# A depthwise convolution moved from VectorE to TensorE, as nine fp32 products with diagonal matrices

**Trace summary.** The page is one execution under the profiler, slowest core; times in us unless marked ns, Lnnn a source line. Parts: engine busy times, 40 slices in busy tenths (PEclk is TensorE's granted clock), DMA queues, the critical chain, the costliest instruction groups (busy, mean ns, idle before and its releaser), DMA issues.

```text
span 302.7 us, 4169 instructions; the slowest of 8 cores (300.1 to 302.7 us)
## 1 busy us (share of the span) xinstructions
PE 214.0 (71%) x1426; PEld 162.0 (54%) x1426; DVE 265.4 (88%) x478; ACT 165.9 (55%) x298; POOL 194.9 (64%) x160
## 2 busy tenths in 40 slices
PE   0651667775979679767797797399497987395961
PEld 0331445654867568645585575376376664272650
DVE  3989999899999967796977899969999899949995
ACT  0344664995999676501208795429547674236710
POOL 3076857848888789992928685819817782716521
PEclk9995895976999799997899999779979997778895
DMA  7953000000000000000000000000100001000003
GB/s 145 245 193 128 0 1 2 0 0 3 0 2 1 0 3 0 2 0 0 2 0 0 3 0 0 2 0 0 69 4 1 0 34 38 0 1 2 0 10 129
DMA packets 4104, 7.72 MB, mean 25 GB/s; under 512 B 498, under 2 KB 2548, under 8 KB 3828
## 3 DMA queue, kind: packets, MB, share of 16 engines
q1 hardware_dynamic: 3216, 5.61, 5.8%
q10 hardware_dynamic: 868, 1.86, 2.4%
HBM read 5.36 MB, written 2.10 MB: 25 GB/s over the span
## 4 chain that ended last, share of the span: by engine, by line
DVE 50%; issue 20%; POOL 17%; PE 9%; ACT 3%; POOLq 0%; DVEq 0%
DVE conv L997 6%; POOL late L854 4%; DVE e_keys L1177 4%; DVE sm L1051 4%; DVE y L1213 3%; DVE late L1187 3%; DVE stA L1005 3%; POOL k_lo L821 3%; DVE mx L1031 2%; DVE k_lo L1047 2%; POOL e_keys L815 2%; DVE x_hi L1023 2%; DVE y L1206 2%; PE psP L428 2%; DVE stB L1148 2%
## 5 line engine op out<-in xcount | busy, mean ns | idle before, releaser
L438 PE MATMUL psM<-w2T,x_lo 128*128 128x256 f16 x128 | 34.8, 304 | 15.7 <-DVE e_keys L1177 15.7
L253 PE MATMUL psP<-proj,conv 128*128 128x256 f32 x64 | 25.5, 540 | 26.3 <-DVE conv L997 23.5
L854 POOL TENSOR_TENSOR late<-late,e_keys 128x512 f32<-128x512 f32 x23 | 33.5, 1458 | 7.6 <-ACT e_keys L672 5.6
L1177 DVE SCALAR_TENSOR_TENSOR e_keys<-late,g2c,x_lo 128x512 f16<-128x512 f32 x32 | 38.2, 1194 | 0.1
L659 ACT ACTIVATE late<-psP,b1c,gelu_scale 128x512 f32<-128x512 f32 x32 | 24.8, 774 | 24.2 <-PE psP L428 23.8
L438 PE MATMUL psM<-w2T,e_keys 128*128 128x256 f16 x128 | 34.9, 304 | 0.0
L997 DVE SCALAR_TENSOR_TENSOR conv<-xpad,cols,conv 128x512 f32<-128x512 f32 (+1 forms) x40 | 33.2, 829 | 1.1
L253 PEld LDWEIGHTS psP<-proj,conv 128*128 128x128 f32 x64 | 15.9, 275 | 30.2 <-DVE conv L997 18.1
L438 PEld LDWEIGHTS psM<-w2T,x_lo 128*128 128x128 f16 x128 | 14.0, 109 | 23.7 <-DVE e_keys L1177 14.7
L815 POOL TENSOR_TENSOR e_keys<-e_keys,rs 128x512 f32<-128x512 f32 x16 | 19.8, 1258 | 5.5 <-DVE rs L1058 5.5
L1187 DVE TENSOR_TENSOR late<-late 128x512 f32<-128x512 f32 x24 | 23.1, 961 | 0.0
(11 more groups left out here) (177 smaller groups left out, 675.1 us busy)
## 6 DMA issues: line engine op xcount, KB each, us to landing
late<-in_w SPq DMA_DIRECT2D x2, 1024.0 KB, 7.9
out<-y SPq DMA_DIRECT2D x6, 256.0 KB, 2.1
xpad<-in_x SPq DMA_DIRECT2D x3, 264.0 KB, 12.1
late<-in_wqk ACTq DMA_DIRECT2D x1, 512.0 KB, 11.5
out<-y SPq DMA_DIRECT2D x4, 128.0 KB, 1.7
bc<-in_bc ACTq DMA_DIRECT2D x1, 384.0 KB, 11.5
late<-in_last ACTq DMA_DIRECT2D x1, 384.0 KB, 13.9
xpad<-in_x SPq DMA_DIRECT2D x1, 330.0 KB, 3.9
```

The lines of the kernel that those rows point to most:

```text
L253: mm(psP[j][:, u * D:(u + 1) * D], conv[:, a // 2 % 2, token:token + P], proj[:, j, :], start=(u == 0), stop=False, skip_group_check=True)
L438: ins = mm(psM[t // 2][:, (t % 2) * D:(t % 2 + 1) * D], ga[:, c % HB, t * P:(t + 1) * P], w2T[:, c, :], start=(c == 0 and t % 2 == 0 and g ...
L854: tt(s12[:, 1, :], s12[:, 1, :], sq[:, c % SB, :], ALU.add).then_inc(S["sum_done"], 1)
L1177: stt(g_lo[:, c % HB, :], g[:, c % GB, :], g2c[:, c:c + 1], g_hi[:, c % HB, :], ALU.mult, ALU.subtract).then_inc(S["glo_done"], 1)
```

**Timings so far.**

- time, median of 3 runs: 310.79 us (302.96 to 311.65)
- span of the profiled execution, slowest core: 302.7 us
- spans of the eight cores: 300.1 to 302.7 us
- busy: PE / DVE / ACT / POOL: 214.0 / 265.4 / 165.9 / 194.9 us
- chain that ended last: DVE 50%, issue 20%, POOL 17%, PE 9%, ACT 3%
- DVE in that chain, conv line L997: 6% of the span
- granted TensorE clock, 60 to 70 / 70 to 80 / 80 to 90 us: 0.83 / 0.66 / 1.00

**Reference program.**

```
y = depthwise_conv3x3(x) + conv_b                # 64 channels, 64x64 pixels, SAME padding
h = gelu(y @ proj_w.T + proj_b)                  # 256 features a token
h = h * rsqrt(mean(h*h) + 1e-4) * norm_w
z = layernorm(h)
q, k = softmax per head of z@Wq + bq and z@Wk + bk ; v = z@Wv + bv   # 16 heads
h = h + ((q @ (k^T v)) / (q . sum k) + q) @ Wo + bo
h = h + ternary_ffn(layernorm(h))                # 256 -> 1024 -> 256, gelu
```

**Change tried.** The nine multiply-adds leave VectorE. VectorE builds nine 128x128 diagonal matrices from the taps at the start (in space of `q_all` that is unused until later). TensorE multiplies shifted windows of `xpad` with them, nine fp32 products into one PSUM bank (`psM[1]`, and `psK[0]` for the second half of the first pair); ScalarE copies the bank to `conv` and adds the bias. To free the bank, both halves of the key-token sums now share `psM[0]`, and are taken out by one instruction.

```diff
--- before.py
+++ after.py
@@ -143,6 +143,7 @@
         sq = e_flat[:, 0:SB * TOK].rearrange("p (k n) -> p k n", n=TOK)
         g_lo = e_flat[:, SB * TOK:2 * SB * TOK].bitcast(F16)[:, 0:HB * TOK].rearrange("p (k n) -> p k n", n=TOK)
         res = [y[:, k, :, :] for k in range(2)]
+        diag = q_all[:].rearrange("p k d -> p (k d)")[:, 0:9 * P].rearrange("p (k c) -> p k c", k=9)
         rden = sb("rden", [P, T, KH, HH])
         stB = sb("stB", [P, T, 6])
         mvB = sb("mvB", [P, T, 2])
@@ -202,6 +203,10 @@
         def vector_high(m, c):
 
             return m == GB_ - 1 and c >= 3 and c % 2 == 1
+
+        def taps_bank(group):
+
+            return psK[0] if group == 1 else psM[1]
 
         STORED = ("stored_even", "stored_odd")
 
@@ -244,9 +249,27 @@
             def _(pe):
                 mm, tr = nc.tensor.matmul, nc.tensor.transpose
 
+                def convolve(pair, taps, group=None):
+
+                    if pair >= ROUNDS:
+                        return
+                    rows = 2 * GR if group is None else GR
+                    at = (group or 0) * GR
+                    for k in taps:
+                        dy, dx = divmod(k, 3)
+                        first = 2 * GR * pair + dy + at
+                        if k == 0:
+                            if group != 1:
+                                pe.wait_ge(S[f"x_in{last_load(pair)}"], 16)
+                                need(pe, S["conv_done"], pair + 1 if pair else 0)
+                        ins = mm(taps_bank(group)[:, at * W:(at + rows) * W].rearrange("p (r w) -> p r w", w=W), diag[:, k, :],
+                                 xpad[:, first:first + rows, dx:dx + W], start=(k == 0), stop=(k == 8), skip_group_check=True)
+                    if k == 8:
+                        ins.then_inc(S["taps_done"], 1)
+
                 def project(a, j):
 
-                    pe.wait_ge(S["conv_step"], 9 * (a + 1 if a < 2 else a // 2 + 2))
+                    pe.wait_ge(S["conv_done"], a + 1 if a < 2 else a // 2 + 2)
                     need(pe, S["ssq_done"], 2 * (a - 1) + j + 1)
                     for u in range(2):
                         token = (2 * (a % 2) + u) * P
@@ -299,8 +322,8 @@
                             pe.wait_ge(S[low], count)
                         for t in range(T):
                             for h in range(KH):
-                                ins = mm(psM[h][:, 0:D], ka[:, a % KR, t, h * P:(h + 1) * P], xa[:, a % XR, t, :],
-                                         start=(a == 0 and n == 0 and t == 0), stop=(a == GA - 1 and n == 2 and t == T - 1), skip_group_check=True)
+                                ins = mm(psM[0][:, h * D:(h + 1) * D], ka[:, a % KR, t, h * P:(h + 1) * P], xa[:, a % XR, t, :],
+                                         start=(a == 0 and n == 0 and t == 0 and h == 0), stop=(a == GA - 1 and n == 2 and t == T - 1), skip_group_check=True)
                     ins.then_inc(S["m_done"], 1)
 
                 def add_abs():
@@ -459,9 +482,13 @@
                     if i == 1:
                         ins.then_inc(S["st_done"], 1)
 
+                pe.wait_ge(S["diag_ready"], 1)
+                convolve(0, range(9), 0)
+                convolve(0, range(9), 1)
                 pe.wait_ge(S["proj_in"], 16)
                 pe.wait_ge(S["consts"], 1)
                 for a in range(GA):
+                    convolve(a // 2 + 1, range(5) if a % 2 == 0 else range(5, 9))
                     project(a, 0)
                     project(a, 1)
                     if a == 3:
@@ -578,6 +605,14 @@
             def _(act):
                 fn = nc.scalar.activation
 
+                def take_conv(pair, group=None):
+                    if pair >= ROUNDS:
+                        return
+                    act.wait_ge(S["taps_done"], (group or 0) + 1 if pair == 0 else pair + 2)
+                    need(act, S["proj_done"], 4 * (pair - 2) + 4)
+                    part = slice(0, 4 * P) if group is None else slice(group * 2 * P, (group + 1) * 2 * P)
+                    fn(conv[:, pair % 2, part], taps_bank(group)[:, part], ACT.Identity, bias=cols[:, CONVB:CONVB + 1]).then_inc(S["conv_done"], 1)
+
                 def gelu_y(a, j):
                     act.wait_ge(S["proj_done"], 2 * a + j + 1)
                     need(act, S["z_done"], 2 * (a - 2) + j + 1)
@@ -680,6 +715,9 @@
                 act.dma_start(wv[:], wv_in).then_inc(S["wvo_in"], 16)
                 act.dma_start(wo[:], wo_in).then_inc(S["wvo_in"], 16)
 
+                act.wait_ge(S["cols_in"], 16)
+                take_conv(0, 0)
+                take_conv(0, 1)
                 for a in range(GA):
                     if a == 2:
                         norm_z(a - 1)
@@ -693,6 +731,8 @@
                         high_keys(a - 5)
                     if a >= 1 and a != 2:
                         norm_z(a - 1)
+                    if a % 2 == 1:
+                        take_conv(a // 2 + 1)
                     if a == 0:
                         act.wait_ge(S["wqk_centred"], 2)
                         fn(wqk_hi[:], wqk_n, ACT.Copy, scale=WS).then_inc(S["wqk_high"], 1)
@@ -978,24 +1018,6 @@
                     ins.then_inc(S["prep_step"], 1)
                     dve.wait_ge(S["prep_step"], steps[0])
 
-                def convolve(pair, k, group=None):
-
-                    if pair >= ROUNDS:
-                        return
-                    dy, dx = divmod(k, 3)
-                    rows = 2 * GR if group is None else GR
-                    first = 2 * GR * pair + dy + (group or 0) * GR
-                    done = 9 * (group if pair == 0 else pair + 1)
-                    win = xpad[:, first:first + rows, dx:dx + W]
-                    acc = conv[:, pair % 2, :].rearrange("p (r w) -> p r w", w=W)[:, (group or 0) * GR:(group or 0) * GR + rows, :]
-                    if k == 0:
-                        dve.wait_ge(S[f"x_in{last_load(pair)}"], 16)
-                        need(dve, S["proj_done"], 4 * (pair - 2) + 4)
-                        ts(acc, win, cols[:, TAPS:TAPS + 1], cols[:, CONVB:CONVB + 1], ALU.mult, ALU.add).then_inc(S["conv_step"], 1)
-                    else:
-                        dve.wait_ge(S["conv_step"], done + k)
-                        stt(acc, win, cols[:, TAPS + k:TAPS + k + 1], acc, ALU.mult, ALU.add).then_inc(S["conv_step"], 1)
-
                 def stats_z(a):
 
                     for t in range(T):
@@ -1108,8 +1130,7 @@
                 def take_m():
 
                     dve.wait_ge(S["m_done"], GA)
-                    for h in range(KH):
-                        ins = ts(m_sb[:, h, :], psM[h][:, 0:D], 1.0 / XS, None, ALU.mult)
+                    ins = ts(m_sb, psM[0][:].rearrange("p (h c) -> p h c", h=KH), 1.0 / XS, None, ALU.mult)
                     ins.then_inc(S["m_out"], 1)
 
                 def heads_only():
@@ -1213,9 +1234,10 @@
                     stt(res[m % 2][:, t, :], g2w_bc[:], smF[:, 5, t:t + 1], res[m % 2][:, t, :], ALU.mult, ALU.add).then_inc(S["fin_done"], 1)
 
                 dve.wait_ge(S["cols_in"], 16)
+                dve.wait_ge(S["consts"], 1)
                 for k in range(9):
-                    convolve(0, k, 0)
-                dve.wait_ge(S["consts"], 1)
+                    ins = ts(diag[:, k, :], ident[:], cols[:, TAPS + k:TAPS + k + 1], None, ALU.mult)
+                ins.then_inc(S["diag_ready"], 1)
                 for part in (0, 32):
                     nc.vector.memset(unit_rows[part:part + 1, :], 1.0 / BROW)
 
@@ -1224,8 +1246,6 @@
                 ts(proj_bias[0:1, :], brow[0:1, :], BROW, None, ALU.mult)
                 step(ts(proj_bias[32:33, :], brow[32:33, :], BROW, None, ALU.mult))
                 stt(proj_bias[32:33, :], brow[32:33, :], BROW, proj_bias[32:33, :], ALU.mult, ALU.subtract).then_inc(S["biases"], 1)
-                for k in range(9):
-                    convolve(0, k, 1)
                 copy(ident16[:], ident[:])
 
                 def split_weights():
@@ -1235,20 +1255,14 @@
                     ts(g2c[:], cols[:, G2:G2 + NC], XS, None, ALU.mult)
 
                 for a in range(GA):
-                    pair = a // 2 + 1
-                    tap = 5 * (a % 2)
-                    convolve(pair, tap)
                     if a >= 5:
                         head_sums(a - 5)
-                    convolve(pair, tap + 1)
                     if a >= 5:
                         invert_sums(a - 5)
                     if a >= 6:
                         low_keys_out(a - 6)
-                    convolve(pair, tap + 2)
                     if a >= 3:
                         top(a - 3, 0)
-                    convolve(pair, tap + 3)
                     if a >= 3:
                         shift(a - 3, 0)
                         top(a - 3, 1)
@@ -1259,8 +1273,6 @@
                     elif a >= 3:
                         high_x(a - 1)
                         shift(a - 3, 1)
-                    if a % 2 == 0:
```

(3 more changed lines are left out.)

**After the run.** Slower: a run takes 4.6% more time than it did.

| | before | after |
|---|---|---|
| time, median | 310.79 us (302.96 to 311.65) | 317.82 us (317.2 to 322.23) |
| ratio after / before | | 1.0462, 95% interval 1.0403 to 1.0521: slower |
| span of the profiled execution, slowest core | 302.7 us | 315.5 us |

Each side has executions in which one die runs at a lower clock; the ratio leaves those out and compares about 303 to 304 us with about 317 to 318 us. It is 4.6 per cent, some 14 us.

What follows compares the result with a forecast made beforehand. VectorE was taken to pace roughly the first 75 us; after the change, a loop through the tap bank delays projections 13 to 20 us, of which about 6 stay: 303 + 6 = 309 us, between 299 and 317.

Steps and rivals of the forecast that it cites:

- The loop: First stage: ScalarE empties the tap bank only after the normalisation, so projections 2 to 6 start 13 to 20 us later.
- VectorE's backlog: Near step 6, VectorE reads tokens at 85 us, projected at 71; unburdened, it leaves about 6 us of the delay.
- the sign: Whole kernel: slower, 309 us against 303; slower by over 2% given 0.45, within 2% 0.33.
- the opening: Before the first projection: diagonals, two groups of nine half taps, five taps of pair 1; about 22 us instead of 9.6.
- The other side: TensorE without breaks keeps full clock, late projections hide in VectorE's backlog: 295 us; faster by over 2% 0.22.
- The belief that VectorE's convolution paced the stage: Roughly first 75 us: VectorE almost always busy, TensorE waits; the change removes 25.4 + 3.4 and 7.8 us from VectorE.

**Why the prediction was wrong.**

- **Main cause of the outcome.** A pair's nine products (taps) share one PSUM bank, and ScalarE empties it at the end of its odd steps, behind gelu, squares and a normalisation, 7.6, 9.1 and 10.0 us after the last tap. TensorE therefore stands 6.21, 4.20 and 5.07 us before it can go on, and then starts at half clock (7.38 us for five taps instead of 4.37). With the emptying moved to the head of the odd steps, and nothing else, the kernel takes 1.0012 times the time of before (0.9989 to 1.0036) instead of 1.0462: the whole loss is in that order.

- **The loop was foreseen, and so was its size at the front.** The prediction said that the first projection would move from 9.6 to about 22 us, and projections 2 to 6 by 13 to 20 us. Measured: the first starts at 22.03 us, steps 2, 3, 4, 5 and 6 at 43.55, 50.10, 67.48, 76.59 and 87.51 us, against 28.97, 36.72, 48.45, 56.49 and 71.38 before: 14.6, 13.4, 19.0, 20.1 and 16.1 us later. One part of the mechanism was narrower than said: the prediction had ScalarE's emptying wait for GpSimd's power, and that wait (1.19 us, up to 33.38 us) shows ahead of the first emptying only. The other two came late by their place in ScalarE's list.

- **The step that failed: how much of the delay VectorE's backlog absorbs.** The prediction kept 6 us of a delay of 13 to 20 (303 + 6 = 309 us), because VectorE took statistics of step 6 near 85 us though the tokens were projected from 71, and read that as a backlog that an unburdened VectorE would work off. Measured: 13.58 us stay to the end of the key stage. So the sign was right and the size less than half. These lines are VectorE's last tap, the first maxima of step 3's logits and the statistics of step 6 before, and a wait and the same statistics after:

```profile
70.38 0.94 DVE L997 SCALAR_TENSOR_TENSOR conv<-xpad,cols,conv 128x512 f32<-128x512 f32 x1
...
81.52 0.68 DVE L1031 TENSOR_REDUCE mx<-psK 128x32 f32<-128x512 f32 x1
...
84.81 0.73 DVE L1005 BATCH_NORM_STATS2 stA<-z_own 128x6 f32<-128x256 f32 x2
```

```profile
86.92 0.69 DVE L1045 CAST x_hi<-xn 128x1020 f16<-128x1020 f32 x1 [3.08 <-ACT xn L634]
...
99.39 0.74 DVE L1027 BATCH_NORM_STATS2 stA<-z_own 128x6 f32<-128x256 f32 x2
```

  From the projection's start it is 13.4 us before (71.38 to 84.81) and 11.9 after (87.51 to 99.39): the unburdened VectorE caught up 1.5 us of 16. The last tap ended at 71.3 us, so none of those 13.4 us was convolution that the change could take away. What looked like a backlog could not be done earlier, as other engines feed it. Up to 81.52 us it is the rest of step 5's list and softmax work of earlier steps; after the change that list stood 3.08 us, up to 86.92, for ScalarE's normalised tokens. From there on VectorE's list has the maxima and the shift of step 3's logits ahead of these statistics, and TensorE's list has those logits behind the projection of step 6. The wait table of the stage (16 to 125 us) after the change fits this (in us: total, times, longest):

```profile
DVE stA L1027 <- POOL z_own L816: 27.5, 3, 17.2
...
DVE mx L1053 <- PE psK L312: 13.6, 3, 9.1
...
DVE x_hi L1045 <- ACT xn L634: 11.5, 5, 3.7
```

  VectorE waits for TensorE's logits, for GpSimd and for ScalarE, all fed by the late projections (17.2 of the 27.5 us are one wait in the opening, for the tokens of step 0). The kernel with the emptying moved to the head of the odd steps shows it without the delay: step 6 is projected from 71.54 us, as in the old kernel, VectorE has no taps, and still its statistics come at 87.71, 16.2 us behind the projection, with a wait of 3.65 us for ScalarE's normalised tokens on the way, up to 76.00. In the old kernel with eight of the nine taps left out the distance is 15.0 us (57.62 to 72.64 us on core 0). In neither kernel does an unburdened VectorE come closer to the projection than the 13.4 us of the old one. The lines of the first of these two kernels:

```profile
76.00 0.69 DVE L1045 CAST x_hi<-xn 128x1020 f16<-128x1020 f32 x1 [3.65 <-ACT xn L634]
...
87.71 0.73 DVE L1027 BATCH_NORM_STATS2 stA<-z_own 128x6 f32<-128x256 f32 x2
```

  An engine that is released from one load does not bring time back when the rest of its list is fed by the delayed one.

- **The other side.** TensorE without breaks at the full clock, with 8 us gained, did not come about: the granted clock was 0.60 from 30 to 40 us and 0.69 from 60 to 70. With the waits filled by idle products the five taps took 4.37 us instead of 7.38, and the kernel 1.0253 times the time of before instead of 1.0462, so the clock is some 6 us of the 14. The Trainium skill, "TensorE: Matmul & The Clock Gate", section "HAM oscillation — how this bites in real kernels", describes the same for waits on DMA: a wait between bursts of matmuls throttles TensorE's clock, and the next burst begins slow. The trace agrees, with waits for ScalarE in place of DMA: 7.38 us behind the wait, 4.37 without it.

- **The opening** was rightly on the path; the prediction gave its 12 us of delay no price of its own. With the first pair back on VectorE the ratio fell from 1.0462 to 1.0346, some 3.5 us (the intervals, 1.0403 to 1.0521 and 1.0268 to 1.0423, overlap), and the waits for the bank stayed as they were.

- **The belief that VectorE's convolution paced the stage** holds, but is worth less than its busy time. With eight of the nine taps left out of the old kernel the time fell by 3.3 per cent, about 10 us, though the taps left out are 33 us of VectorE. With the bank emptied early the moved convolution reaches only the time of before. The change's own opening may account for about a third of that gain, if it costs there what it cost in the kernel with the late emptying (1.2 per cent); where the rest goes was not measured apart.

**What to carry to other kernels.**

When work goes to an engine that needs another engine to empty its bank, look up where in that engine's list the emptying stands, and what it stands behind. Two moved lines in ScalarE's list were worth 4.5 per cent here (1.0462 to 1.0012), with one bank and the same products. The Trainium skill, "Perfetto Trace Analysis", section "Optimizing Tensor Performance", advises letting independent groups of matmuls rotate through PSUM banks so that the emptying overlaps the next group. No run here tried more banks; with the emptying moved, one bank was enough for this kernel to reach the old time: pair 1's last taps ran from 25.30 us, 3.60 long, and the bank was emptied from 28.94; pair 3's was emptied 2.3 us after its last tap, and still no tap or projection waited for it.

A backlog on the old bottleneck hides a delay only as far as its items do not depend on the delayed work: for each item, follow which projection or which logits feed it before counting it as slack.

**Not expected of the hardware.**

Nothing new in kind. In size: one fp32 tap of 512 columns costs TensorE 0.87 us at the full clock (4.37 / 5) even with windows of `xpad` whose rows are 66 elements apart, against the 0.87 to 0.94 us that two 256-column fp32 products of the projection took before the change. Keeping TensorE busy with useless products through three waits of 4 to 6 us made this kernel 2.1 per cent faster without shortening a wait.
